# A two-layer graph network on 3,125 nodes: one pipeline for turns, norm and gate, and five edge groups moved to later units

## The edit

Turns of sums, addition, statistics, norm, turn and logits become one loop over tiles with no barrier between; the turn of a tile's normalised rows comes eight tiles behind the turn of its sums. The addition to `z` and the power -1/2 go to GpSimd, the norm to ScalarE as one activation, and the gate's weights are loaded earlier. The one-hot matrices `ohb` and `oha` become fp32r, with a buffer of their own for every second group; ScalarE multiplies `oha` by the node number. `tabi` is copied ahead of the sums for the experts' biases. In the second edge stage every fifth step of the key and value loop has no group, and every second return unit has two.

```diff
-Q_ROWS = Q_MOE + NG
+Q_ROWS = Q_MOE
+TURN_LAG = 8
-W_KV = NGA - 2 * NG
+W_KV = NGA - 3 * NG
-    ohb = sb("ohb", [P, 2, GT, P], F32, s6m)
-    oha = sb("oha", [TP, 2, 2, GT, 2 * NUN], F32, s6m)
+    ohb = sb("ohb", [P, 2, 2, GT, P], R32, s6m)
+    oha = sb("oha", [TP, 2, 2, GT, 2 * NUN], R32, s6m)
...
+    def kv_group(n):
+        return n - n // GT if n % GT != GT - 1 else None
+    def ret_groups(m):
+        k = W_KV + m + m // 2
+        return range(k, k + 1 + m % 2)
...
# GpSimd
-        stage_end(pool, 4)
+        for n in range(NT + 3):
+            if n < NT:
+                pool.wait_ge(s["g_used"], n + 1)
+                nc.gpsimd.tensor_tensor(z[:, n, :], z[:, n, :], gout[:, n % 2, :], ALU.add).then_inc(s["z_add"], 1)
+            if n >= 3:
+                t = n - 3
+                pool.wait_ge(s["z_ve"], past["z_ve"] + 2 * (t + 1))
+                me.link(pool, nc.gpsimd.tensor_tensor(rs6[:, 2, t:t + 1], rs6[:, 0, t:t + 1], mhalf[:, 0:1], ALU.pow))
+                me.join(pool)
+                nc.gpsimd.tensor_tensor(rs6[:, 3, t:t + 1], rs6[:, 1, t:t + 1], rs6[:, 2, t:t + 1], ALU.mult).then_inc(s["z_nr"], 1)
...
# TensorE
-        for t in range(NT):
+        def turn_sums(t):
             if t >= 3:
                 pe.wait_ge(s["g_used"], t - 2)
...
-        stage_end(pe, 4)
-        turn_tile(0)
-        for n in range(NT):
-            if n + 1 < NT:
-                turn_tile(n + 1)
-            tile_logits(n)
+        for n in range(NT + TURN_LAG + 1):
+            if n < NT:
+                turn_sums(n)
+            if 0 <= n - TURN_LAG < NT:
+                turn_tile(n - TURN_LAG)
+            if n > TURN_LAG:
+                tile_logits(n - TURN_LAG - 1)
...
         for g in range(NG):
-            pe.wait_ge(s["dve_go"], 9 + RR + g)
+            pe.wait_ge(s["hot_w"], past["hot_w"] + (g + 1) * GT)
...
-                windows(n)
-            elif n == NT:
-                windows(n)
+            if n <= NT and kv_group(n) is not None:
+                windows(kv_group(n))
...
-            windows(W_KV + m)
+            for n in ret_groups(m):
+                windows(n)
...
# ScalarE
-        gate_root(0)
-        ...
+        for n in range(NT + 1):
+            if n < NT:
+                act.wait_ge(s["z_nr"], past["z_nr"] + n + 1)
+                ...
+                nc.scalar.activation(gate_rows(n // GT)[:, n % GT, :], z[:, n, :], ACT.Identity, bias=rs6[:, 3, n:n + 1],
+                                     scale=rs6[:, 2, n:n + 1]).then_inc(s["hn_ready"], 1)
+            if n:
+                act.wait_ge(s["t_ps"], GT + T_MOE + n)
+                ...
+                nc.scalar.activation(hn_T(n - 1)[:, :, 0:TP], ..., ACT.Copy).then_inc(s["t_hi"], 1)
...
+        for g in range(NG):
+            act.wait_ge(s["dve_go"], 9 + RR + g)
+            for j in range(GT):
+                nc.scalar.mul(oha[:, g % 2, :, j, :], oha[:, g % 2, :, j, :].bitcast(F32), idf[:, g * GT + j:g * GT + j + 1]).then_inc(s["hot_w"], 1)
-        act.wait_ge(s["tab_go"], past["tab_go"] + 2)
+        act.wait_ge(s["b1_go"], past["b1_go"] + 1)
...
# VectorE (gate_stats and gate_apply, five tiles at a time, go)
-        stage_end(dve, 4)
+        inverted = invert(0, sums(0))
+        for n in range(NT + 2):
+            if n + 1 < NT:
+                summed = sums(n + 1)
+            if n >= 2:
+                t = n - 2
+                dve.wait_ge(s["z_add"], past["z_add"] + t + 1)
+                me(nc.vector.bn_stats(st6[:, t % GT, :], zt(t)))
+                spread = me.value
+            if n < NT:
+                dve.wait_ge(me.sem, inverted)
+                nc.vector.tensor_tensor(gout[:, n % 2, :]..., by_feature(n)[:, 0:MH, 0:MF], den..., ALU.mult).then_inc(s["g_used"], 1)
+            if n + 1 < NT:
+                inverted = invert(n + 1, summed)
+            if n >= 2:
+                dve.wait_ge(me.sem, spread)
+                me(nc.vector.bn_aggr(mv6[:, t, :], st6[:, t % GT, :]))
+                me.join(dve)
+                nc.vector.tensor_scalar(rs6[:, 0, t:t + 1], mv6[:, t, 1:2], EPS, None, ALU.add).then_inc(s["z_ve"], 1)
+                nc.vector.tensor_scalar(rs6[:, 1, t:t + 1], mv6[:, t, 0:1], -1.0, None, ALU.mult).then_inc(s["z_ve"], 1)
+            if n >= GT + 6 and n % GT == 1:
+                gate_logits6(n // GT - 2)
...
-            me.link(dve, nc.vector.tensor_tensor(oha..., ALU.is_equal))
-            nc.vector.tensor_tensor(oha[:, g % 2], oha[:, g % 2], idf..., ALU.mult).then_inc(s["dve_go"], 1)
+            nc.vector.tensor_tensor(oha..., ALU.is_equal).then_inc(s["dve_go"], 1)
...
-            add_windows1(W_KV + m)
+            for n in ret_groups(m):
+                add_windows1(n)
```

More of the change, by code:

```diff
@@ L229, in build @@
     cx = sb("cx", [P, H, P], F32, s0)
+    s0.close()
+    s0 = ExitStack()
+    gth = sb("gth", [P, 2, H, P], F32, s0)
+    mv6 = sb("mv6", [TP, NT, 2], F32, s0)
+    rs6 = sb("rs6", [TP, 4, NT], F32, s0)
+    lg6 = sb("lg6", [TP, NT, NE], F32, s0)
+    gw6 = sb("gw6", [P, H, NE], F32, s0)
+    lgb6 = sb("lgb6", [TP, NE], F32, s0)
     s0.close()
@@ L382, in build @@
     wt8 = sb("wt8", [TP, NE], F32, s6m)
-    mv6 = sb("mv6", [TP, NT, 2], F32, s6m)
-    rs6 = sb("rs6", [TP, 3, NT], F32, s6m)
-    ohb = sb("ohb", [P, 2, GT, P], F32, s6m)
-    oha = sb("oha", [TP, 2, 2, GT, 2 * NUN], F32, s6m)
-    lg6 = sb("lg6", [TP, NT, NE], F32, s6m)
+    ohb = sb("ohb", [P, 2, 2, GT, P], R32, s6m)
+    oha = sb("oha", [TP, 2, 2, GT, 2 * NUN], R32, s6m)
     cc = sb("cc", [TP, NT, NE], F32, s6m)
-    gw6 = sb("gw6", [P, H, NE], F32, s6m)
-    lgb6 = sb("lgb6", [TP, NE], F32, s6m)
     s6m.close()
@@ L579, in build @@
                             ("x_ld3", "f_ld0", 0), ("x_ld4", "f_ld1", 0), ("be6_ld", "w_ld", 48),
+                            ("z_add", "tn_T", NL), ("z_ve", "cx_ps", NL), ("z_nr", "cx_go", NL), ("hot_w", "bq_ps", NL), ("b1_go", "bq_ev", NL),
                             ("tab_go", "tn_go", NL), ("acc1_0", "ta_go", NL), ("xg_ld0", "gat0", 16 * GC * NCG), ("xg_ld1", "gat1", 16 * GC * NCG),
@@ L641, in hn_T @@
     def hn_T(n):
-        return ohb[:, :, :, :].rearrange("p k j b -> p (k j b)")[:, n % 2 * 2 * P:(n % 2 + 1) * 2 * P].rearrange("p (h c) -> p h c", h=H)
+        return gth[:, n % 2]
     def hot_b(g):
-        return hn2[:, :, :].rearrange("p j d -> p (j d)").rearrange("p (k j b) -> p k j b", k=2, j=GT) if g % 2 else ohb
+        return ohb[:, g % 2]
     def gate_rows(g):
@@ L812, in _ @@
             sp.dma_start(to, of).then_inc(s["xin_ld"], 16)
+        sp.dma_start(gw6[:, :, :], a["L0_ffn_gate_w"].rearrange("(h p) e -> p h e", p=P)).then_inc(s["p6_ld"], 16)
+        sp.dma_start(lgb6[:, :], a["L0_ffn_gate_b"].rearrange("(o e) -> o e", o=1).to_broadcast([TP, NE])).then_inc(s["p6_ld"], 16)
         with sp.Fori(1, NCG // 2) as i:
@@ L825, in _ @@
         stage_end(sp, 3)
-        stage_end(sp, 4)
-        sp.dma_start(gw6[:, :, :], a["L0_ffn_gate_w"].rearrange("(h p) e -> p h e", p=P)).then_inc(s["p6_ld"], 16)
-        sp.dma_start(lgb6[:, :], a["L0_ffn_gate_b"].rearrange("(o e) -> o e", o=1).to_broadcast([TP, NE])).then_inc(s["p6_ld"], 16)
         for e in range(NE):
@@ L919, in _ @@
         sp.wait_ge(s["out_st"], 32 * NG)
-        stage_end(sp, 5)
+        stage_end(sp, 4)
     @block.gpsimd
@@ L1142, in _ @@
         head_roots(NTA, NT)
-        stage_end(pool, 5)
+        stage_end(pool, 4)
     @block.tensor
@@ L1917, in _ @@
             unit_d(end - 1, last_tile(end - 1))
-        stage_end(pe, 5)
+        stage_end(pe, 4)
     @block.scalar
@@ L2156, in _ @@
         stage_end(act, 3)
[L2157 to L2162, removed]
-        gate_root(0)
[L2165 to L2172, removed]
+        for n in range(NT + 1):
+            if n < NT:
+                act.wait_ge(s["z_nr"], past["z_nr"] + n + 1)
+                if n >= 2 * GT:
+                    if n % GT == 0:
+                        act.wait_ge(s[f"row2_st{n // GT % 2}"], past[f"row2_st{n // GT % 2}"] + 32 * (n // GT // 2))
+                    act.wait_ge(s["t_ps"], T_MOE + n - GT + 1)
+                nc.scalar.activation(gate_rows(n // GT)[:, n % GT, :], z[:, n, :], ACT.Identity, bias=rs6[:, 3, n:n + 1],
+                                     scale=rs6[:, 2, n:n + 1]).then_inc(s["hn_ready"], 1)
+            if n:
+                act.wait_ge(s["t_ps"], GT + T_MOE + n)
+                if n >= 3:
+                    act.wait_ge(s["y_ps"], Y_MOE + n - 2)
+                nc.scalar.activation(hn_T(n - 1)[:, :, 0:TP], pt[:, (n - 1) % 2, 0:H * P].rearrange("p (h c) -> p h c", h=H)[:, :, 0:TP],
                                      ACT.Copy).then_inc(s["t_hi"], 1)
@@ L2347, in _ @@
                     split_upper(w + 1, part)
-        stage_end(act, 5)
+        stage_end(act, 4)
     @block.vector
@@ L3118, in _ @@
         dve.wait_ge(s["p6_ld"], 32)
[L3120 to L3142, removed]
         def gate_logits6(g):
@@ L3148, in gate_logits6 @@
```

(28 more changed lines are left out.)

## What the kernel has to compute

```python
xn = _layernorm(x, axis=-1)                                     # x: 3125 x 256, 50,000 edges
x = x + _L0_gnn_ref(xn, edge_index, edge_attr_2, ...) + _L0_mix_ref(xn[None], ...)[0]
x = x + _L0_ffn_ref(_layernorm(x, axis=-1)[None], ...)[0]       # 8 experts, best two of each node
xn = _layernorm(x, axis=-1)
x = x + _L1_gnn_ref(xn, edge_index, ...) + _L1_mix_ref(xn[None], ...)[0]
x = x + _L1_ffn_ref(_layernorm(x, axis=-1)[None], ...)[0]

# _L0_gnn_ref ends with, for each of 4 heads:
norm = exp_scores / (sum_exp[dst] + 1e-10)
outs = [segment_sum(messages * norm[:, hd:hd + 1], dst, num_segments=N) for hd in range(H)]
# _L0_ffn_ref begins with:
logits = xf @ gate_w + gate_b
top2_vals, top2_idx = jax.lax.top_k(jax.nn.softmax(logits, axis=-1), 2)
# _L1_gnn_ref begins with:
summed = segment_sum(x[src], dst, num_segments=n)
# _L1_mix_ref: q, k, v; k and v normalised per head; kv = k^T v / n; out = q kv; then an MLP of the returned rows
```

## Where the time went without the edit

| what | before |
|---|---|
| time, median of 3 runs (lowest, highest) | 2715.19 us (2711.66, 2715.43) |
| the profiled execution: its own time, its span | 2717.73 us, 2716.0 us |
| busy: TensorE, VectorE, ScalarE, GpSimd | 90%, 65%, 49%, 45% |
| 1450 to 1500 us: TensorE busy, VectorE busy, granted clock | 37.65, 41.29 us, 0.50 |
| 1500 to 1550 us: the same | 32.78, 33.33 us, 0.50 |
| 1900 to 1950 us: the same | 36.46, 37.05 us, 0.93 |
| 2050 to 2100 us: the same | 49.72, 37.26 us, 1.00 |

### Profiler output for the unedited kernel

The page is one execution under the profiler, slowest core; times in us unless marked ns, Lnnn a source line. Parts: engine busy times, 40 slices in busy tenths (PEclk is TensorE's granted clock), DMA queues, the critical chain, the costliest instruction groups (busy, mean ns, idle before and its releaser), DMA issues. The chain is left out here.

```text
span 2716.0 us, 46306 instructions
## 1 busy us (share of the span) xinstructions
PE 2448.3 (90%) x16076; PEld 2260.7 (83%) x16076; DVE 1757.8 (65%) x4289; ACT 1337.9 (49%) x2870; POOL 1208.9 (45%) x1327
## 2 busy tenths in 40 slices
PE   7888999899989998997997799967779899999998
PEld 6778998899988998996666788855669799998998
DVE  6566877677767776764667623236777677777565
ACT  4334556466645654554551122233225366665687
POOL 1323444245525551565871032245777377776000
PEclk9889999999999999998996599976989699999799
DMA  5211112111111111124322354535766066776011
GB/s 113 70 39 40 39 41 78 32 40 44 47 60 43 43 44 50 46 59 96 88 84 74 102 168 146 143 109 170 200 197 178 29 203 205 218 218 179 24 36 31
DMA packets 150282, 259.73 MB, mean 96 GB/s; under 512 B 35713, under 2 KB 95884, under 8 KB 149926
## 3 DMA queue, kind: packets, MB, share of 16 engines
q0 software_dynamic: 49632, 145.61, 19.9%
q1 hardware_dynamic: 100422, 111.17, 13.7%
HBM read 219.88 MB, written 36.82 MB: 95 GB/s over the span
## 5 line engine op out<-in xcount | busy, mean ns | idle before, releaser
L961 POOL DMA_INDIRECT gat<-table,srcT x400 | 415.5, 1039 | 351.9 <-DVE m L2793 225.1
L1107 POOL DMA_INDIRECT x_rows<-table,srcT x392 | 401.9, 1025 | 185.9 <-issue 123.0
L617 PE MATMUL pa<-w,act 128*125 128x256 f32 x2400 | 358.9, 288 | 13.1 <-DVE act L2552 12.9
L617 PE MATMUL pb<-hT,w 128*128 128x378 f32 (+1 forms) x1920 | 336.6, 311 | 2.6 <-ACT gf L1969 1.6
L617 PEld LDWEIGHTS pa<-w,act 128*125 128x125 f32 x2400 | 314.2, 187 | 18.0 <-DVE act L2552 17.9
L617 PEld LDWEIGHTS pb<-hT,w 128*128 128x128 f32 x1920 | 287.1, 190 | 4.9 <-ACT gf L1969 2.0
L2251 ACT ACTIVATE gf<-pb,bne 128x378 f32<-128x378 f32 (+1 forms) x320 | 194.2, 607 | 153.9 <-PE pb L617 141.6
L2552 DVE TENSOR_TENSOR act<-gf,act 128x378 fp32r<-128x378 f32 (+1 forms) x320 | 153.6, 483 | 107.6 <-ACT act L1972 105.7
L1969 ACT ACTIVATE gf<-pb,b1s 128x378 f32<-128x378 f32 (+1 forms) x320 | 165.9, 518 | 107.8 <-PE pb L617 97.0
L1073 POOL DMA_INDIRECT xtok<-table,tabi x64 | 61.0, 954 | 261.3 <-PE pt L1607 137.0
L2184 ACT ACTIVATE hid<-pb,b1u 128x256 f32<-128x256 f32 x128 | 60.7, 474 | 218.3 <-PE pb L1618 218.3
(11 more groups left out here) (517 smaller groups left out, 5622.5 us busy)
## 6 DMA issues: line engine op xcount, KB each, us to landing
e<-in_L_ffn_W_dram SPq DMA_DIRECT2D x40, 512.0 KB, 4.6
spill<-m SPq DMA_DIRECT2D x80, 170.0 KB, 2.0
msg<-spill SPq DMA_DIRECT2D x40, 340.0 KB, 2.9
yslots<-yo SPq DMA_DIRECT2D x64, 128.0 KB, 2.2
fraw<-in_L_ffn_W_dram SPq DMA_DIRECT2D x32, 256.0 KB
w1r<-in_L_mix_W_dram SPq DMA_DIRECT2D x7, 1024.0 KB, 5.0
gat<-table,srcT POOLq DMA_INDIRECT x400
x_rows<-table,srcT POOLq DMA_INDIRECT x392, 3.7
```

Source lines behind the costliest of these rows:

```text
L617: mm = nc.tensor.matmul(ps, lhs(l), rhs(r), start=first and n == 0, stop=last and n == 2)
L961: pool.indirect_dma_start(out=gat[:, i % 2, c, :], out_offset=None, in_=table0, in_offset=bass.IndirectOffsetOnAxis(ap=srcT[:, i * GC + c: ...
L1107: pool.indirect_dma_start(out=x_rows[:, n % UB, c, :].bitcast(F32), out_offset=None, in_=table1, in_offset=bass.IndirectOffsetOnAxis(ap=sr ...
```

## Expected

It took TensorE's idle gap at the gate, TensorE's passes in the placing and GpSimd's gather stream as limits; 9.5 + 8.4 - 1 + 3, about 20 us, gave 2695 us, range 2686 to 2706.

## Measured

Faster: a run takes 0.75% less time than it did.

| | before | after |
|---|---|---|
| time, median of 6 runs (lowest, highest) | 2714.65 us (2710.89, 2721.09) | 2698.16 us (2691.82, 2703.79) |
| ratio, 95% interval | | 0.9925 (0.991, 0.9939) |
| the profiled execution: its own time, its span | 2717.73 us, 2716.0 us | 2691.82 us, 2690.1 us |

What follows compares the result with a forecast made beforehand.

Steps and rivals of the forecast that it cites:

- the merged loop: Gate: turns of sums and of normalised rows merged, filling TensorE's 12.3 us idle gap; 9.5 us expected.
- the moved groups: Second edge stage: tile stage loses some 22 us, return units take nearly all back; 3 us expected.
- the placing matrix: One-hot products that place nodes, made fp32r: 16.4 us instead of 24.8, so 8.4 us expected.
- late clock: At the experts: TensorE's clock may rise late and take 1 us from the gain.
- the term of 2.5 us: Gate: first nine tiles at VectorE's pace, 1.3 us a tile against 1.06, so about 2.5 us come back.
- the 100 records would become 50 at nearly the old price: Placing matrix: 100 passes, 21.61 us, become 50 one-pass fp32r products at a pass's price; TensorE about 10.9 us.
- VectorE's five groups become the limit: Placing matrix: with TensorE at about 10.9 us, VectorE's five groups of 1.49 + 0.74 us set the time.
- the stream of gathers bounds the key and value steps: Second edge stage: GpSimd issues gathers almost without pause during key and value tiles, 106 in 140 us, 1.32 each.
- fewer waits for TensorE: Second edge stage: after the key and value tiles GpSimd waits for TensorE only some 10 us.
- the starved return units: Second edge stage: return units take back nearly all of 22 us; losing TensorE's clock was one condition for ending slower.

Runs made afterwards that it cites:

- the kernel with the gate part alone: The changed kernel with the five moved edge groups put back; 2702.78 us against 2715.48 for the kernel before, ratio 0.9951 (0.9934 to 0.9968).

## Afterwards

### Why the prediction was right, and where a step missed

The forecast was 2695 us, 20 faster; the time came 20 us lower by the ratio, 16.5 by the medians. The main cause is the one that was forecast: TensorE no longer stands idle between the turns of the sums and the turns of the normalised rows. The stretch from the first turn to the last logits went from 67.1 to 54.7 us, 12.4 of the 21.6 us that the stretches of the two traces show. That the sum came out so close is in part luck, as misses cancel: the merged loop gave 2.9 us more than forecast and the moved groups 2.0 more, the placing matrix gave 2.9 less, and the way to the experts with its late clock cost 2.9 instead of 1.

*The merged loop, forecast at 9.5 us, measured at 12.4.* The forecast took the gap of 12.3 us as won and gave 2.5 back, because the first nine tiles would run at VectorE's pace, an estimated 1.3 us a tile against 1.06 (12.3 less 2.5 is 9.8, and not 9.5). The mechanism held, the term of 2.5 us was mis-sized: VectorE's pace was 1.19 us a tile, and it held for six of the nine tiles only, so VectorE took up the ninth sum 9.1 us after the first turn began instead of 8.4, and 0.6 us came back. From there on the loop saves nothing of TensorE's own work: 2.21 us a tile is what a turn of sums (1.06) and a turn of rows with its logits (1.15) took in the kernel before. The remaining 0.7 us were not traced further. What the forecast did not price is GpSimd, which got the addition and the power: with all sums ahead of the turns, and no barrier, GpSimd's 1.51 us a tile set the pace and the stretch took 62.8 us. The interleaving hides that behind TensorE's 2.21 us. VectorE's relief matters less: with the addition and the norm back on it, the merged loop took 58.0 us.

*The placing matrix, forecast at 8.4 us, measured at 5.5* (24.8 to 19.3). That the 100 records would become 50 at nearly the old price held: ten in about 2.3 us a group. The step that failed is "VectorE's five groups become the limit". VectorE needs 2.3 us a group, but there were two buffers, and a buffer came back only after VectorE, ScalarE and TensorE had each had it in turn: 6.4 us for two groups. With a third buffer the stretch took 16.8 us, beside the 16.4 that the forecast had (the terms that it names add up to 16.2). The Trainium skill, in "FP8 and Floating Point Precision", section "TensorE Precision Notes", gives a true fp32 product four passes through the array; in this trace such a product leaves two records, of 216 ns each at 1.2 GHz, and the fp32r one a single record of 230, so the saving here is a half by the measurement.

*The late clock, forecast at 1 us.* The mechanism held, the term was too small. When the experts' products began, the granted clock was 0.50 to 0.57 for 3.5 us, where in the kernel before it was 1.00. The first four products took 1.93 us instead of 1.13, and the seventeenth began 8.9 us after the first instead of 7.3, so this cost 1.6 us. In all five traces with the new gate these are 8.7 to 9.9 us, in the three with the old one 7.2 to 7.3. Another 1.3 us, which the forecast did not have, went between the table of places and the experts' first product (7.9 against 6.7): the gathered rows landed 0.5 us later, and the copy of their turn then waited 0.8 us for VectorE, because the biases' sums and the loading of the experts' numbers now come after the table.

*The moved groups, forecast at 3 us.* The traces show 5.0 us: the key and value steps lost 25.2 and the return units took 20.2 back (forecast some 22 and nearly all of it). Alone, the move showed 6.8 us in its trace, and by the times a ratio of 0.999 (0.9974 to 1.0007), so that it pays at all rests on the traces. There it is clear: from the first gather to the head's first product the five kernels with moved groups took 217.5 to 219.5 us, the two with unmoved groups and all gathers 224.3 and 225.9. That the stream of gathers bounds the key and value steps held: with half the gathers left out, they fell from 155.6 to 118.4 us. All 160 gathers ahead of the head remained and went on almost without pause, and the starved return units had a granted clock of 0.92 instead of 0.97.

Where the 5 us come from is a size that the forecast did not have. The 160 gathers took 217.9 us instead of 223.5; the pauses between them came to 55.6 us, before to 55.4, so fewer waits for TensorE, of which the forecast named some 10 us, gave nothing. But a gather held GpSimd for 1014 ns on average instead of 1051, 5.8 us less over 160. The other four kernels with moved groups show 1012 to 1023 ns, the kernel with the gate part alone, its groups unmoved, 1058. About half of the 5.8 us goes with five long operations of VectorE, the additions of biases to `z` for five tiles at a time: against 945 ns a gather, the gathers that ran beside them took 5.9 us more before and 3.2 after. No run moves these additions, so the cause is not shown, and the other half stays open. The Trainium skill, in "DMA: Bandwidth & Descriptors", section "Anatomy of one DMA — SWDGE (gpsimd) path", calls the generation of descriptors small and says that many can be sent before it shows. For gathers of 128 rows this trace differs: each held GpSimd for at least 0.94 us and began no sooner than 1.25 us after the one ahead of it.

### What to carry to other kernels

Look for the idle time of the limiting engine at a boundary of stages and count it as the gain of merging the two stages, then check the pace of every engine in the merged loop, also of the one that takes over work, before fixing the lag. Where a producer, a helper and a consumer pass a buffer round, divide the sum of their times by the number of buffers and compare that with the slowest of them: here 2.3, 1.6 and 2.4 us over two buffers made 3.2 us a group, and with a third buffer the pace fell to the 2.3 us of the slowest. Work moved out of a stage bound by a stream of gathers does not take the stream away: of 25.2 us won here, 20.2 came back in the later stage, and the pauses of the stream did not shrink.

### What the runs showed of the hardware

TensorE's granted clock stayed at 1.2 GHz through 40 us in which the engine was busy without a pause. The windows of the kernel after (window, length, then busy us and instructions of TensorE, its weight loads, VectorE, ScalarE, GpSimd, granted clock as a share of 2.4 GHz, share of the DMA engines, GB/s):

```profile
1450.00:1460.00 10.00, 10.00 (x51) 9.86 (x50) 7.95 (x53) 4.89 (x10) 8.99 (x21) 0.50 0.33 41
1460.00:1470.00 10.00, 10.00 (x52) 10.00 (x52) 5.33 (x36) 3.46 (x8) 6.86 (x15) 0.50 0.29 91
1470.00:1480.00 10.00, 10.00 (x52) 10.00 (x51) 5.96 (x39) 4.32 (x10) 6.16 (x14) 0.50 0.38 108
1480.00:1490.00 10.00, 10.00 (x53) 10.00 (x52) 6.13 (x39) 4.32 (x10) 6.26 (x14) 0.50 0.38 116
...
1550.00:1560.00 10.00, 10.00 (x50) 8.81 (x49) 2.60 (x6) 2.37 (x5) 9.17 (x5) 1.00 0.68 191
```

In the last window the experts run, at 2.4 GHz. Filling the gap did not raise the clock, so the merged loop gains the idle time alone.

GpSimd took 0.72 us for an addition of 125 rows of 256 that VectorE did in 0.42, and 0.55 us for the power of a single column.

In the kernel before, a gather that ran beside one long addition of VectorE took up to 2.3 us instead of 0.95. From its timeline, GpSimd and VectorE:

```profile
2054.25 0.95 POOL L1107 DMA_INDIRECT x_rows<-table,srcT  x1 [0.30 <-issue]
2055.43 1.48 DVE L3563 TENSOR_TENSOR z<-z,bsum 125x1280 f32<-125x1280 f32 x1
2055.50 2.23 POOL L1107 DMA_INDIRECT x_rows<-table,srcT  x1 [0.30 <-issue]
```

All five gathers of over 1.5 us among the 160 of the kernel before ran beside such an addition, and so did both of the kernel after (1.72 and 2.16 us). No run changes the additions, so this is seen together and not shown as cause.
